# Second attention of a two-layer block: a head's decays in eight TensorE products instead of twelve

## What was changed

The mask tile `maskT` becomes four copies of the 128x128 mask side by side. A head's decays begin with one product that writes the mask over all 512 columns of the bank. The query rows are then added in three products: tiles 0 and 1 together in one of 256 columns, tile 3 and tile 2 in one of 128 each. The key terms stay four products of 128 columns. The sum that ends in the bank has the same terms in another order.

```diff
-        maskT = sb(ctx, "maskT", [P, P], BF16)
+        maskT = sb(ctx, "maskT", [P, NT, P], BF16)
...
-                pool.memset(maskT[:, :], 0.0).then_inc(s_mask, 1)
+                pool.memset(maskT[:, :, :], 0.0).then_inc(s_mask, 1)
                 pool.wait_ge(s_mask, 1)
-                pool.affine_select(out=maskT[:, :], in_=maskT[:, :], compare_op=ALU.is_ge, fill=MASKED,
-                                   base=0, pattern=[[1, P]], channel_multiplier=-1).then_inc(s_mask, 1)
+                pool.affine_select(out=maskT[:, :, :], in_=maskT[:, :, :], compare_op=ALU.is_ge, fill=MASKED,
+                                   base=0, pattern=[[0, NT], [1, P]], channel_multiplier=-1).then_inc(s_mask, 1)
...
                         if not first:
                             pe.wait_ge(s_de, b * H1 + h)
+                        nc.tensor.matmul(DECAY, identb[:, :], maskT[:, :, :].rearrange("p i s -> p (i s)"), start=True, stop=False,
+                                         skip_group_check=True)
+                        for k, j, n in ((0, 0, 2), (2, 3, 1), (3, 2, 1)):
+                            nc.tensor.matmul(DECAY[:, k * P:(k + n) * P], selg[:, h, :], gp[par][:, j * P:(j + n) * P], start=False, stop=False,
+                                             skip_group_check=True)
                         for k, j in enumerate(DIAG):
-                            dst, cols = DECAY[:, k * P:(k + 1) * P], slice(j * P, (j + 1) * P)
-                            nc.tensor.matmul(dst, selg[:, h, :], gp[par][:, cols], start=True, stop=False)
-                            nc.tensor.matmul(dst, gn[par][:, cols], selg[:, h, :], start=False, stop=False)
-                            last = nc.tensor.matmul(dst, identb[:, :], maskT[:, :], start=False, stop=True)
+                            last = nc.tensor.matmul(DECAY[:, k * P:(k + 1) * P], gn[par][:, j * P:(j + 1) * P], selg[:, h, :],
+                                                    start=False, stop=True, skip_group_check=True)
                         last.then_inc(s_dg, 1)
```

## The program it belongs to

```python
log_g = jax.nn.log_sigmoid(qkvgr[..., 3 * C:].astype(jnp.float32))
log_G = jnp.cumsum(log_g, axis=1).transpose(0, 2, 1)
S = jnp.einsum('bhtd,bhsd->bhts', Q, K)
Tm = DEG * jnp.log(jnp.abs(S) + EPS) + jnp.log(jnp.float32(scale))
Z = Tm + log_G[..., :, None] - log_G[..., None, :]
Z = jnp.where(mask, Z, -jnp.inf)          # mask: lower triangle, s <= t
P = jnp.exp(Z - Z_rowmax)
norm = jnp.sum(P, axis=-1)
O = jnp.einsum('bhts,bhsd->bhtd', P, V)
y = O / norm[..., None]
```

## Baseline

| | |
|---|---|
| time, median of 3 runs | 3508.37 us (3501.8 to 3515.51) |
| the profiled execution's own time | 3512.99 us |
| its span | 3511.3 us |
| mean granted TensorE clock | 0.916 |
| TensorE products busy | 2906.4 us, 83% of the span |
| TensorE weight loads busy | 2256.6 us, 64% |
| VectorE busy | 2547.2 us, 73% |
| ScalarE busy | 2033.3 us, 58% |
| GpSimd busy | 1296.5 us, 37% |

### Profiler output for the unedited kernel

The page is one execution under the profiler, slowest core; times in us unless marked ns, Lnnn a source line. Parts: engine busy times, 40 slices in busy tenths (PEclk is TensorE's granted clock), DMA queues, the critical chain, the costliest instruction groups (busy, mean ns, idle before and its releaser), DMA issues. The chain is left out here.

```text
span 3511.3 us, 74362 instructions
## 1 busy us (share of the span) xinstructions
PE 2906.4 (83%) x23225; PEld 2256.6 (64%) x23226; DVE 2547.2 (73%) x7087; ACT 2033.3 (58%) x4998; POOL 1296.5 (37%) x1569
## 2 busy tenths in 40 slices
PE   5999999999999954999973787777777877628998
PEld 3777777777777743799962565565565656516777
DVE  4999999999999869433336787777877778764444
ACT  3777777777777730455543666666665766523443
POOL 0000000000000021577764676666756666615430
PEclk7999999999999987999985898889988889868999
DMA  3101001011001121111132000000000000021111
GB/s 92 32 28 30 29 29 31 28 31 30 28 31 28 31 79 39 33 47 47 46 81 58 1 2 2 2 1 2 2 2 2 1 2 2 22 82 40 39 38 30
DMA packets 97822, 103.72 MB, mean 30 GB/s; under 512 B 22800, under 2 KB 73104, under 8 KB 96928
## 3 DMA queue, kind: packets, MB, share of 16 engines
q1 hardware_dynamic: 84720, 74.08, 7.2%
q0 software_dynamic: 12832, 26.31, 2.7%
HBM read 78.32 MB, written 22.02 MB: 29 GB/s over the span
## 5 line engine op out<-in xcount | busy, mean ns | idle before, releaser
L567 ACT ACTIVATE PN<-duo,nmax 128x512 f32<-128x512 f32 (+3 forms) x1024 | 526.1, 525 | 297.9 <-DVE nmax L451 294.8
L1620 DVE TENSOR_SCALAR PT<-duo 128x384 int32<-128x384 int32 (+1 forms) x768 | 413.4, 592 | 232.8 <-PE duo L1810 225.1
L451 DVE CUSTOM_DVE_ANT_0 duo<-duo,maskW 128x512 f32<-128x512 f32 (+3 forms) x1024 | 474.8, 514 | 21.4 <-PE duo L633 21.2
L1697 ACT ACTIVATE PT<-PT 128x384 f32<-128x384 f32 (+1 forms) x768 | 373.5, 553 | 188.8 <-DVE PT L1620 187.9
L244 POOL TENSOR_TENSOR rstd<-mv,half 128x4 f32<-128x4 f32 x32 | 32.5, 1014 | 1072.7 <-DVE mv L228 1072.6
L632 PE MATMUL duo<-KH,QS 128*128 128x256 f32 (+2 forms) x1024 | 386.4, 388 | 6.4 <-DVE QS L440 2.9
L647 PE MATMUL duo<-ident,PN 128*128 128x128 f32 x2560 | 348.8, 275 | 1.3 <-DVE PT L474 1.3
L647 PEld LDWEIGHTS duo<-ident,PN 128*128 128x128 f32 x2560 | 288.7, 141 | 68.1 <-issue 45.7
L1518 POOL TENSOR_TENSOR PT<-PT,Dg 128x256 f32<-128x256 f32 x256 | 195.8, 765 | 340.6 <-ACT PT L1697 340.2
L474 DVE COPY PT<-duo 128x512 f32<-128x512 f32 x384 | 261.6, 681 | 79.1 <-PE duo L647 77.9
L633 PE MATMUL duo<-KL,QS 128*128 128x256 f32 (+2 forms) x1024 | 316.7, 325 | 0.0
(11 more groups left out here) (377 smaller groups left out, 7266.7 us busy)
## 6 DMA issues: line engine op xcount, KB each, us to landing
RS<-recd SPq DMA_DIRECT2D x256, 128.0 KB, 2.9
rows<-hn_h SPq DMA_DIRECT2D x32, 256.0 KB, 2.3
yg<-ffn SPq DMA_DIRECT2D x32, 256.0 KB, 3.5
W<-in_w SPq DMA_DIRECT2D x3, 1792.0 KB, 12.7
X<-in_x SPq DMA_DIRECT2D x16, 256.0 KB, 5.5
Y<-in_w SPq DMA_DIRECT2D x2, 2048.0 KB, 9.9
out<-X SPq DMA_DIRECT2D x16, 256.0 KB, 2.3
hg<-rows,idx POOLq DMA_INDIRECT x136, 2.6
```

The costliest lines, as they stand in the source:

```text
L451: ins = nc.vector.tensor_tensor_reduce(out=tile, in0=tile, in1=maskW[:, (NT - 1 - i) * P:S], scale=-1.0, scalar=-MASKED, op0=ALU.add, op1= ...
L567: ins = act.activation(PN[:, h % 4, pc:pc + (i + 1) * P], bank[(3 * h + k) % SRING][:, c:c + (i + 1) * P], ACT.Exp, bias=nmax[:, h % 2, i: ...
L1620: nc.vector.tensor_scalar(PT[:, h % PRING, c:c + w].bitcast(I32), bank[(3 * h + k) % SRING][:, m:m + w].bitcast(I32), 0x7FFFFFFF, None, AL ...
L1697: act.activation(pt, pt, ACT.Square, bias=POW_EPS * QUARTER, scale=QUARTER).then_inc(s_p, 1)
```

## On the chip

New time over old: 0.9947, so faster.

The kernel with the change takes 3483.57 us (median of 7 runs, 3479.41 to 3493.36) beside 3507.93 us for the kernel before in the same comparison. The ratio is 0.9947, with a 95% interval of 0.9934 to 0.9961: 0.53% faster, about 19 us by the ratio, 24 us by the two medians. The profiled execution has a span of 3486.5 us and a mean granted clock of 0.922.

The account below looks back on a forecast made before the run. No engine was taken as full in the second attention; a ring of waits between engines bounds its heads. Products saving up to 2 us and a mask costing 1 to 2 us, perhaps hidden, gave 0 to -2 us: 3507 us, from 3495 to 3516.

Parts of the forecast that it names:

- The group of decays does not get shorter: Second attention, TensorE: columns set the pace, 1,536 both times, and weight loads already hide behind them.
- The saving of 0.01 us a head: Decay group on TensorE: four products less save at most 4 x 2 ns, 0.01 us a head.
- The sum: Whole kernel: products' saving and GpSimd's wider mask together give 0 to -2 us, so 3507 us.
- The strongest way to faster: Decay group costs by product: 0.22 us a head, 56 us over 256 heads, half on the ring; faster overall 0.10.
- The 2 us forecast for the products: Second attention: 0.01 us a head over 256 heads gives 2 us, if all is on the path.
- The wider mask costs GpSimd 1 to 2 us once: Mask of 512 columns on GpSimd: an estimated 1 to 2 us once, perhaps beside other work.
- A different pattern of the granted clock: Whole kernel: could move the time either way by some us; three earlier times already spread by 14 us.

## Looking back

### Why the prediction was wrong

**The main cause.** The kernel became 0.53% faster (ratio 0.9947, 0.9934 to 0.9961) mainly because the change moved the place of TensorE's loop in its code, and not because the loop has fewer products. With all twelve products kept and 128 instructions that do nothing useful put ahead of the loop (and as many behind it), the kernel took 3485.49 us, ratio 0.9947 (0.9927 to 0.9967); with 32 ahead and 480 behind, 0.9937 (0.9916 to 0.9958). With the eight products and the loop's head put back to where it had been, it took 3495.8 us beside 3501.33, ratio 0.9989 (0.9973 to 1.0005): 3.9 us are left of about 19, and by the interval at most 9.5. Padding of the kernel before by 256 instructions, a whole block of code, changed nothing (0.9999, 0.998 to 1.0018).

**How it works.** In each of the six jumps back of the batch loop TensorE's queue stands still: in the kernel before the jump took 3.8 us, two instructions ran, and the queue stopped for another 3.1 us. The first scores of a pass came 7.0 us after the jump instruction, mean of six jumps, and VectorE stood up to 8.7 us at a time for them. After the change the jump took 5.0 us in the pass shown and no second stop followed; the mean is 4.7 us. That is 2.3 us for each of six jumps, 13.6 us by the unrounded sums (41.7 and 28.0 us). At each jump of the kernel before a block of code began to arrive 0.9 to 1.1 us after the jump instruction started, and a second one 0.7 to 0.8 us after the queue had gone on. The second block comes in the changed kernel as well, 4.3 to 5.8 us after the start of the jump, but there nothing stops for it. So this is how the traces read: if the loop's head lies a few instructions ahead of the end of a block, the second load is waited for as well.

Jumps of TensorE without such a load are short. In the same trace of before, the loop of the first attention, line L388 with 1,053 instructions in TensorE's queue a pass, jumps back in 0.21 to 0.23 us, and from 250 to 1000 us, within that loop, the code queue of TensorE (q8) has no packet. The batch loop of the second attention, L1429, has 2,744 a pass. Duration in ns, least, median and most; the least of each is the jump that is not taken:

```profile
L388 PEldq COMPARE_BRANCH  x14: 83/215/234, 208.7 to 1158.3; - x14
L1429 PEldq COMPARE_BRANCH  x7: 83/3755/3817, 2127.0 to 2983.7; - x7
```

The Trainium skill, page "Runtime: NRT & Kernel Launch", section "Instruction fetch mechanics", says that code is refilled in blocks of 16 KiB, 256 instructions, and that a taken branch to a place outside the two blocks then in reach has to fetch the target's block before it goes on. The traces agree with the size, 8 packets of 16.4 KB less for 2,048 instructions less, and with a fetch at the jump, 3.4 to 5.0 us in the passes shown. They do not agree with a reach of two blocks: the loop of 1,053 instructions is over four blocks long and jumped back without a fetch.

**Point by point.**

- *The group of decays does not get shorter, since 1,536 columns stay 1,536.* Right. From the first product of the group to the next scores it was 0.64 us before and 0.63 us after at full clock. The saving of 0.01 us a head was forecast.
- *The sum is 0 to -2 us and the time 3507 us; its terms are the products and GpSimd's wider mask.* This is the step that failed: it was 3483.57 us, outside the range of 3495 to 3516. The sum counted what the instructions cost when they run. That 136 of them leave the code ahead of the loop, which moves the loop's head, was not in it at all, and so put at nothing; in the runs with twelve products that term alone measured 0.53 and 0.63%. The row for it was there: a list of TensorE's waits of the kernel before has, from 2200 to 2600 us, the line below, three waits of up to 6.0 us for nothing that the profile shows, one in each pass of the loop. It was not asked what they are.

```profile
PE duo L1810 <- issue: 17.0, 3, 6.0
```

- *The strongest way to faster: cost goes by the product and not by the column, 3480 us.* The number came near by luck, the mechanism did not hold: the group of decays is as long as before, and at the same place of the code eight products save 3.9 us by the ratio, between 9.5 us saved and 1.8 us lost. The 2 us forecast for the products lie within that interval. In 48 heads, six of every second sequence, TensorE had its full clock in both traces, and they took 155.6 us before and 155.7 us after, from scores to scores.
- *The wider mask costs GpSimd 1 to 2 us once.* The memset went from 0.20 to 0.52 us and the select from 0.29 to 0.64 us, 0.67 us together, less than forecast, and the first scores of the attention began at 1924.6 us instead of 1924.3.
- *A different pattern of the granted clock moves some us either way.* It did, in the same direction as the jumps. The whole difference lies between the first head's scores and the last one's (1102.6 us before, 1076.8 after); the jumps are 13.6 us of these 25.9, by the unrounded times, and 12.3 us remain. They do not lie right behind a jump. The rows below have one pass before and one after, each the first two heads and then the next two, from scores to scores; the clock is the last number but two.

```profile
2277.50:2283.30 5.80, 5.80 (x39) 5.50 (x40) 4.02 (x10) 3.46 (x7) 1.42 (x2) 0.57 0.01 3
2283.30:2295.90 12.60, 8.52 (x122) 6.98 (x120) 7.44 (x22) 5.32 (x10) 10.42 (x16) 0.86 0.01 2
```

```profile
2268.70:2273.80 5.10, 5.10 (x32) 4.33 (x32) 3.33 (x7) 3.23 (x8) 1.43 (x2) 0.66 0.02 5
2273.80:2288.00 14.20, 9.40 (x115) 7.19 (x112) 8.14 (x26) 5.70 (x12) 11.31 (x17) 0.76 0.01 2
```

After the shorter stop (TensorE idle for 3.94 us instead of 5.96) the first two heads run at a higher clock and are 0.7 us shorter, but the next two run at a lower one and are 1.6 us longer. Over the six passes 3.9 us are gained and 8.1 us lost there. The gain lies elsewhere, again where the clock is higher: the first four heads of every second sequence took 156.8 us at 0.72 before and 146.0 us at 0.80 after, and three heads late in the other sequences 104.4 us at 0.90 and 97.2 us at 0.98. Over the whole attention the clock was 0.88 and 0.90.

This remainder does not need fewer products: in the trace with all twelve and 128 instructions of padding ahead of the loop the same stretch took 1077.0 us, 14.9 us less than before in the jumps and 10.7 us less in the rest. How the place of the code leads to the higher clock is not shown. A part of the products is not excluded either. The one trace with eight products at the old place has 1040.2 us outside the jumps, beside 1061.0 before, but it came from an execution at the fast end of its runs (3489.40 us, of 3489.01 to 3508.17); over all runs of a comparison the mean clock was 0.921 for the kernel before, 0.924 with twelve products moved by 32 or 128 instructions, and 0.923 with eight at the old place.

### What to carry to other kernels

A change that adds or removes instructions in or ahead of a loop moves its code, and with it the cost of each jump back: here 19 us of 3508, more than the forecast gave the change itself. The loops in question here are long: the one of 1,053 TensorE instructions a pass paid 0.2 us a jump, the one of 2,744 paid 3.6 to 3.8 us and the second stop. Look for waits for "issue" at the first instruction of each pass, count the passes, and price them. To tell what a change is worth, measure it with the loop's head at the same place (count instructions from the trace: here a plain fp32 product is four, a bf16 one two), or try the kernel before with a little padding ahead of the loop: eight small products ahead of the loop, and 120 behind it, gave all that this change gave.

### What the runs showed that was not expected

- TensorE stood 3.3 to 5.0 us in the jump instruction itself at the jumps back of the second attention, in all eight kernels, and another 2.8 to 3.4 us where, by this reading, a block of code ended two instructions behind the loop's head. Where another block had begun to arrive 0.1 to 0.9 us after the jump instruction's start, just ahead of the target's, the jump took 4.3 to 5.0 us; elsewhere 3.3 to 4.1. That fits the mean delays: 4.7 us in the changed kernel, where three of six jumps met such a block, and 4.0 with twelve products moved by 32 instructions, where none did. The jump at the end of the last pass, which is not taken, took 0.08 us.
- Where the block ended ten instructions behind the head, in the midst of the first scores, the second stop was still there (1.3 to 1.9 us of idle time), and yet the time was 3487.46 us, ratio 0.9949, that of the changed kernel within the intervals.
- The other queues stand at this jump as well, in all eight kernels: the next register instruction of the loop's line started 2.7 to 3.1 us after VectorE's jump instruction was over and 2.4 to 3.4 us after ScalarE's, but 0.2 us after GpSimd's.
- Each product with plain fp32 operands stands twice in TensorE's stream: 128 in the source were 256 products and 256 weight loads in the trace, beside one each for a bf16 product (1,024 of L1765 for 256 heads with four).
- 512 columns in one product and in four of 128 go at one pace: 0.22 us from the start of the mask's product to that of the query rows, 55 ns for 128 columns, at full clock.
